# Band matrices of a depthwise convolution, fetched from tap rows in DRAM instead of built by TensorE and ScalarE

**Trace summary.** The page is one execution under the profiler, slowest core; times in us unless marked ns, Lnnn a source line. Parts: engine busy times, 40 slices in busy tenths (PEclk is TensorE's granted clock), DMA queues, the critical chain, the costliest instruction groups (busy, mean ns, idle before and its releaser), DMA issues.

```text
span 581.2 us, 10809 instructions
## 1 busy us (share of the span) xinstructions
PE 505.6 (87%) x3486; PEld 439.4 (76%) x3486; DVE 470.8 (81%) x1150; ACT 351.6 (60%) x843; POOL 242.2 (42%) x125
## 2 busy tenths in 40 slices
PE   3899397856868899889888989988999999999995
PEld 3677275645657678768766878777999999999995
DVE  5887389557978887887788785678999999999995
ACT  2449663955256365446635653654878888888860
POOL 5365155534742553354245425563224243252220
PEclk9999699868989999999999999988999999999998
DMA  7007020202021122022200000101535436333635
GB/s 249 35 5 250 10 74 0 73 0 74 0 74 32 41 72 72 3 69 72 72 0 1 1 1 1 33 2 48 160 92 147 120 93 184 99 99 106 193 91 144
DMA packets 48921, 42.05 MB, mean 72 GB/s; under 512 B 8276, under 2 KB 42656, under 8 KB 48896
## 3 DMA queue, kind: packets, MB, share of 16 engines
q1 hardware_dynamic: 48384, 41.72, 24.5%
q0 software_dynamic: 512, 0.01, 0.1%
HBM read 24.82 MB, written 16.90 MB: 72 GB/s over the span
## 4 chain that ended last, share of the span: by engine, by line
PE 61%; DVE 20%; issue 8%; ACT 5%; POOL 3%; DMA 2%; SPq 1%; DVEq 0%; POOLq 0%; ACTq 0%
PE bank L1063 10%; PE bank L958 10%; PE bank L1065 9%; PE bank L1064 9%; DVE bn L649 5%; PE bank L890 4%; PE bank L1026 4%; PE bank L993 3%; DVE back L625 3%; ACT taps L498 2%; PE bank L1017 2%; PE bank L903 2%; PE bank L1003 2%; PE bank L941 2%; POOL yT L427 2%
## 5 line engine op out<-in xcount | busy, mean ns | idle before, releaser
L505 ACT ACTIVATE band<-bank,edge 128x192 f32<-128x192 f32 x488 | 153.7, 530 | 38.8 <-PE bank L1065 30.5
L460 POOL TENSOR_TENSOR yT<-yT,soft_room 128x2048 f32 (+3 forms) x18 | 67.7, 3762 | 106.2 <-DMA soft_room<-shift_rows 104.8
L1063 PE MATMUL bank<-yT,band 128*128 (+1 forms) x512 | 105.3, 288 | 2.9 <-POOL yT L460 2.9
L1065 PE MATMUL bank<-yT,band 128*128 (+1 forms) x512 | 100.2, 278 | 0.0
L1064 PE MATMUL bank<-yT,band 128*128 (+1 forms) x512 | 96.9, 271 | 0.0
L410 POOL TENSOR_TENSOR band<-yT 128x2048 f32 (+1 forms) x14 | 50.5, 3606 | 110.1 <-ACT yT L518 110.1
L958 PE MATMUL bank<-nt_room,band 128*128 128x256 f32 x352 | 87.8, 390 | 0.5 <-ACT yT L518 0.5
L1063 PEld LDWEIGHTS bank<-yT,band 128*128 128x128 f32 x512 | 78.7, 194 | 4.5 <-issue 3.1
L1065 PEld LDWEIGHTS bank<-yT,band 128*128 128x128 f32 x512 | 79.0, 195 | 0.0
L1064 PEld LDWEIGHTS bank<-yT,band 128*128 128x128 f32 x512 | 78.9, 195 | 0.0
L958 PEld LDWEIGHTS bank<-nt_room,band 128*128 128x128 f32 x352 | 67.6, 198 | 10.0 <-ACT yT L518 0.9
(11 more groups left out here) (115 smaller groups left out, 900.4 us busy)
## 6 DMA issues: line engine op xcount, KB each, us to landing
out<-yT SPq DMA_DIRECT2D x15, 1024.0 KB, 5.8
yT<-in_x SPq DMA_DIRECT2D x10, 1024.0 KB, 5.5
band<-in_x SPq DMA_DIRECT2D x5, 1024.0 KB, 5.5
weights<-table_rows SPq DMA_DIRECT2D x16, 256.0 KB, 3.4
soft_room<-shift_rows SPq DMA_DIRECT2D x16, 128.0 KB, 6.1
band<-in_x SPq DMA_DIRECT2D x2, 512.0 KB, 4.4
out<-yT SPq DMA_DIRECT2D x2, 512.0 KB, 3.8
yT<-book_wide SPq DMA_DIRECT2D x12, 49.0 KB
```

The source lines that it names most:

```text
L460: return pool.tensor_tensor(own, own, shifts[:, u, chans, images].rearrange("p c b -> p b c").unsqueeze(3) .to_broadcast([P, images.stop - ...
L505: ins = nc.scalar.activation(dst, src, ACT.Copy, scale=keep)
L1063: T.matmul(dst[:, c, :, :], band[:, par, ch * KINDS + 1, :], src, start=True, stop=False)
L1065: ins = T.matmul(dst[:, c, :, 0:HG - 1], band[:, par, ch * KINDS, :], src[:, :, 1:HG], start=False, stop=True)
```

**Timings so far.**

| | PE | VectorE | ScalarE | GpSimd | PE clock | DMA share |
|---|---|---|---|---|---|---|
| whole, busy us of 581.2 | 505.6 | 470.8 | 351.6 | 242.2 | | |
| 20 to 165 us | 106.84 | 106.82 | 83.22 | 70.59 | 0.90 | 0.16 |
| 165 to 345 us | 166.21 | 146.67 | 95.01 | 78.03 | 0.99 | 0.13 |
| 345 to 400 us | 47.86 | 36.27 | 26.40 | 25.19 | 0.94 | 0.08 |
| 400 to 576 us | 174.67 | 166.94 | 140.85 | 59.19 | 1.00 | 0.44 |

**Computes.**

```python
# layer 1: attention over channels within heads of 32 channels, after a group norm (32 groups)
p = einsum('oc,bchw->bohw', W_qkv, gn(x)) + b_qkv          # q = k = v = p
att = softmax(einsum('bhdn,bhen->bhde', p, p) * (h*w) ** -0.5)
x = x + einsum('oc,bchw->bohw', W_proj, einsum('bhde,bhen->bhdn', att, p)) + b_proj
# layer 2: depthwise 7 x 7 convolution, padding 3; the taps are drawn from a book of 2048 values
idx = (ch * 1337 + kh * 7919 + kw * 2971 + 3 * 104729) % 2048
weight = codebook[idx] * signs                              # signs alternate by a parity of ch, kh, kw
x = x + conv_depthwise(gn(x), weight) + bias
```

**Change tried.** The book is first copied 14 times into DRAM, and 8 plain DMAs of SyncE, with 4-byte elements, read it in permuted order, in place of GpSimd's 16 indirect ones. 28 DMAs place the taps in DRAM as `taps7`; 4 more copy it, each shifted by one column position, into `taps_win`, so that the band rows of four neighbouring columns of a block are one long row each. The bands then stay float32 and are fetched by 8 DMAs a block, each of 16 partitions with up to 7680 bytes; SyncE issues four of them, ScalarE the other four, once the block two before is convolved. The zeros outside the windows are loaded once for each of the two buffers, with the first fetch. `band` changes its layout: the 128 columns of one matrix lie 48 elements (192 bytes) apart instead of side by side. The three parts, the 0/1 matrices, their products and all band copies are gone. The convolution's result now alternates between two sets of four PSUM banks.

```diff
-        taps = sb("taps", [PARTS * TAPS, C, SLOTS], BF16)
         ident, mask, ones = sb("ident", [P, P]), sb("mask", [P, P]), sb("ones", [P, P])
         squares = sb("squares", [P, 4, C // CH // 32, CH, B])
-        band = sb("band", [P, 2, CB * KINDS, P])
-        work = band[:, :, :, :].rearrange("p a k q -> p (a k q)")
+        band = sb("band", [P, 2, COLS, KINDS, CB])
+        work = band[:, :, :, :, :].rearrange("p a q k c -> p (a q k c)")
...
+        zeros = slab(B // 2, NBLK * WI * REACH * ROWS * CELL // P)
+        ZERO_ROW = CELL * W
         book_wide = nc.dram_tensor("book_wide", (COPIES * BOOK,), F32, kind="Internal").ap()
+        book_turns = nc.dram_tensor("book_turns", (PERM_COPIES, BOOK), F32, kind="Internal").ap()
+        taps7 = nc.dram_tensor("taps7", (NBLK, ROWS, KS, ROWS, KINDS, CB), F32, kind="Internal").ap()
+        zero_row = nc.dram_tensor("zero_row", (ZERO_ROW,), F32, kind="Internal").ap()
+        taps_win = nc.dram_tensor("taps_win", (NBLK, WI, ROWS, REACH, CELL), F32, kind="Internal").ap()
...
-        SPREAD = bank[0:4]
-        CONV = bank[4:8]
+        CONV = [bank[0:4], bank[4:8]]
...
-        def band_columns(par, f):
-            for u in range(2):
-                src = SPREAD[f][:, u * CB * SLOTS:(u + 1) * CB * SLOTS].rearrange("p (k r) -> p k r", r=ROWS)
-                for wo in range(2 * f + u, W, NEAR):
-                    yield band[:, par, :, wo * ROWS:(wo + 1) * ROWS], src, edge[:, wo:wo + 1]
+        def window_load(eng, k, par, groups):
+            for j, first, end in groups:
+                src = taps_win[k, :, :, first - WI * j + KS // 2:end - WI * j + KS // 2, :]
+                dst = band[WI * ROWS * j:WI * ROWS * (j + 1), par, first * ROWS:end * ROWS, :, :]
+                eng.dma_start(dst.rearrange("p q k c -> p (q k c)"), src.rearrange("i r m e -> (i r) (m e)"))\
+                   .then_inc(band_loaded[par], 16)
+        def clipped(lo, hi):
+            return [(j, max(first, lo), min(end, hi)) for j, first, end in WINDOWS if max(first, lo) < min(end, hi)]
+        def sides(lo, hi):
+            return [(j, a, b) for j, first, end in WINDOWS
+                    for a, b in ((lo, min(first, hi)), (max(end, lo), hi)) if a < b]
+        def first_load(eng, par, lo, hi):
+            window_load(eng, par, par, clipped(lo, hi))
+            for j, first, end in sides(lo, hi):
+                dst = band[WI * ROWS * j:WI * ROWS * (j + 1), par, first * ROWS:end * ROWS, :, :]
+                eng.dma_start(dst.rearrange("p q k c -> p (q k c)"), zero_row[0:(end - first) * CELL].partition_broadcast(WI * ROWS))\
+                   .then_inc(band_loaded[par], 16)
+        CUT = 4096 // CELL
+        def first_loads(*cuts):
+            return sum(len(clipped(lo, hi)) + len(sides(lo, hi)) for lo, hi in cuts)
+        FIRST_LOADS = first_loads((0, CUT), (CUT, W)), first_loads((0, W))
...
-            sp.dma_start(perm, perm_d).then_inc(perm_loaded, 16)
+            sp.dma_start(book_turns, book.rearrange("n o -> o n").to_broadcast([PERM_COPIES, BOOK])).then_inc(book_turned, 16)
...
+            sp.wait_ge(book_turned, 16)
+            for turn in range(P // 16):
+                sp.dma_start(book_sb[16 * turn:16 * (turn + 1), :],
+                             bass.AP(book_turns.tensor, PERM_START + PERM_TURN * turn, [[PERM_ROW, 16], [PERM_COL, 16]]),
+                             allow_slow_non_contiguous=True)\
+                  .then_inc(book_gathered, 16)
+            sp.wait_ge(room_zeroed, 1)
+            for dst, words in ((taps7.rearrange("k r d o t c -> (k r d o t c)"), NBLK * ROWS * KS * CELL),
+                               (taps_win.rearrange("k i r m e -> (k i r m e)"), NBLK * WI * ROWS * REACH * CELL),
+                               (zero_row, ZERO_ROW)):
+                sp.dma_start(dst.rearrange("(p n) -> p n", p=P), zeros[:, 0:words // P]).then_inc(pads_zeroed, 16)
             sp.wait_ge(book_signed, 1)
             sp.dma_start(book_wide.rearrange("(k p j) -> p k j", k=COPIES, p=P),
                          book_sb.unsqueeze(1).to_broadcast([P, COPIES, BOOK // P])).then_inc(book_stored, 16)
-            sp.wait_ge(book_stored, 16)
-            sp.wait_ge(room_zeroed, 1)
-            for q in range(PARTS):
+            def place_taps():
+                sp.wait_ge(book_stored, 16)
+                sp.wait_ge(pads_zeroed, 3 * 16)
                 for r in range(ROWS):
-                    src = bass.AP(book_wide.tensor, TAP_START + (KS - 1) * TAP_H, [[TAP_W, KS], [-TAP_H, KS], [1, C]])
-                    sp.dma_start(gathered[q * TAPS + r * KS:q * TAPS + (r + 1) * KS, r + 1:r + 1 + KS, :], src)\
-                      .then_inc(taps_gathered, 16)
+                    for t in range(KS):
+                        kind, ro = (r + 1 + t) // ROWS, (r + 1 + t) % ROWS
+                        src = bass.AP(book_wide.tensor, TAP_START + (KS - 1 - t) * TAP_H + (KS - 1) * TAP_W,
+                                      [[CB, NBLK], [-TAP_W, KS], [1, CB]])
+                        sp.dma_start(taps7[:, r, :, ro, kind, :], src).then_inc(taps_stored, 16)
+            def widen_taps():
+                sp.wait_ge(taps_stored, ROWS * KS * 16)
+                for i in range(WI):
+                    dst, src = taps_win[:, i, :, i:i + KS, :], taps7.rearrange("k r d o t c -> k r (d o t c)")
+                    sp.dma_start(dst.rearrange("k r m e -> k r (m e)"), src).then_inc(wide_stored, 16)
             def load_later(i, turn):
                 sp.wait_ge(x_normed, (i - 2) * CH)
                 load(i, turn)
-            with sp.Fori(0, (B - 4) // 3) as it:
+            load_later(3, 0)
+            place_taps()
+            load_later(4, 1)
+            load_later(5, 2)
+            widen_taps()
+            with sp.Fori(1, (B - 4) // 3) as it:
                 for u in range(3):
                     load_later(it * 3 + (3 + u), u)
             load_later(B - 1, (B - 1) % 3)
-            sp.wait_ge(s_done, B)
-            sp.dma_start(spread.bitcast(U16), spread_d).then_inc(spread_loaded, 16)
+            sp.wait_ge(wide_stored, WI * 16)
+            sp.wait_ge(gram_done, B * 2)
+            first_load(sp, 0, 0, CUT)
+            sp.wait_ge(n_done, B)
+            first_load(sp, 0, CUT, W)
...
+            sp.wait_ge(x1_done[1], B * 2)
+            sp.wait_ge(sq_summed, B)
+            first_load(sp, 1, 0, W)
             def store(k):
                 sp.dma_start(out_v[:, k, :, :], block_of(yT, k).rearrange("p b c h -> p b (c h)")).then_inc(stored, 16)
-            with sp.Fori(0, NBLK // 2 - 1) as it:
-                for u in range(2):
-                    k = it * 2 + u
-                    sp.wait_ge(y_ready, k + 2)
-                    load_shifts(k + 2, u)
-                    sp.wait_ge(sum_ready, k * (CB // QUAD) + CB // QUAD)
-                    load_tables(k + 2, u)
-                    store(k)
+            for k in range(NBLK - 2):
+                sp.wait_ge(y_ready, k + 2)
+                load_shifts(k + 2, k % 2)
+                sp.wait_ge(conv_done, k * (CB // QUAD) + CB // QUAD)
+                window_load(sp, k + 2, k % 2, WINDOWS[0::2])
+                sp.wait_ge(sum_ready, k * (CB // QUAD) + CB // QUAD)
+                load_tables(k + 2, k % 2)
+                store(k)
...
-            def tap_rest(q, piece):
-                left, own = (PARTS - 1 - q) * TAPS, slice(piece * SLOTS // TAP_PIECES, (piece + 1) * SLOTS // TAP_PIECES)
-                part, whole = taps[0:left, :, own].rearrange("p c e -> p e c"), gathered[0:left, own, :]
-                pool.wait_ge(part_ready, q + 1)
-                pool.tensor_tensor(part if q == PARTS - 2 else whole, whole, part, ALU.subtract).then_inc(rest_ready, 1)
             pool.wait_ge(fixed_ready, 1)
             power(0)
-            pool.wait_ge(consts_loaded, N_CONST * 16)
-            pool.wait_ge(perm_loaded, 16)
-            for j in range(BOOK // P):
-                if j == GATHERS_FIRST:
-                    power(1)
-                pool.indirect_dma_start(book_sb[:, j:j + 1], None, book,
-                                        bass.IndirectOffsetOnAxis(ap=perm[:, j:j + 1], axis=0))\
-                    .then_inc(book_gathered, 16)
-            pool.wait_ge(book_gathered, BOOK // P * 16)
+            pool.wait_ge(book_gathered, P // 16 * 16)
             pool.tensor_scalar(book_sb[:, TAP_0 % 2::2], book_sb[:, TAP_0 % 2::2], -1.0, None, ALU.mult)\
                 .then_inc(book_signed, 1)
+            power(1)
             power(2)
             square(0, first=True)
-            pieces = [(q, piece) for q in range(PARTS - 1) for piece in range(TAP_PIECES)]
-            for i in range(3, 3 + len(pieces)):
-                power(i)
-                tap_rest(*pieces[i - 3])
-                square(i - 2)
-            with pool.Fori(3 + len(pieces), B) as i:
+            with pool.Fori(3, B) as i:
                 power(i)
                 square(i - 2)
...
```

(136 more changed lines are left out.)

**Effect.** Slower: a run takes 22.8% more time than it did.

The changed kernel takes 714.67 us (median of four runs, 713.23 to 715.15) against 582.03 us for the kernel before in the same comparison: a ratio of 1.2281, 95% interval 1.2243 to 1.2319. The profiled execution has a span of 713.3 us, 132.1 us longer than before (581.2).

A forecast was written before the change was run, and what follows sets the result against it. It took a cross-engine chain per image to bound attention, and nearly full TensorE and VectorE the convolution. 581.6 us less 30 (attention), 0 (transition) and 2 (convolution) gave 550 us, range 536 to 605.

The forecast's parts named there:

- the strongest way to slower: Convolution: weight loads of columns 192 bytes apart double, a block takes 20.8 us, kernel near 694 us; slower in all 0.28.
- a weight load at 192 bytes keeps its pace: Convolution: loads keep pace with the products despite the stride, so TensorE takes about 10.4 us a block without spreads.
- The attention stage gives 30 us of 37: Attention stage: 37 us lost to gathers, tap copies and subtractions leave the compute engines; 30 us counted as won.
- The passage from attention to block 1 counted as 0: Transition: some 8 us of VectorE band copies go, the second band buffer's load takes about 12 us; counted 0.
- VectorE's 11.2 us a block leave only 2 us to win in the convolution: Convolution: VectorE needs 11.2 us a block and has only some 7 us of waits to win; counted -2 us.
- The band loads fit: Convolution: band loads add 1 MB a block to 1.4 MB in 11.2 us, fitting at the 300 GB/s seen.

**Why the prediction was wrong.**

The main cause of the 132 us is the layout of the band buffer that the new DMAs ask for. The 128 columns of a band matrix lie 192 bytes apart, and with its float32 weight load of 128 columns a TensorE pass then takes 217 ns, where it took 112 ns with the columns side by side. TensorE has 96 passes in a block, so a block takes 20.9 us, where it took 11.6 in the kernel before with its spread products. It was shown in both directions: with the changed kernel's loads reading columns side by side, and nothing else touched, the time fell from 714.67 to 567.79 us; with the old kernel's loads reading them 192 bytes apart it rose from 580.31 to 732.21 us (one run).

The forecast was 550 us, in a range that ended at 605. It named a weight load slowed to twice its time by the new distance as the strongest way to slower, put at 694 us. Point by point:

1. **The step that failed: a weight load at 192 bytes keeps its pace.** The sum took TensorE at 10.4 us a block, where 20.9 were measured, and the forecast gave every way to slower together a chance of 0.28. The profile had the warning: loads and products ran at the same pace, so the load had no slack at all. It had no row of a load with distant columns, and there the range should have reached to both outcomes. The block of 20.8 us that the doubled load was said to give was right to 0.1. Its 694 us was 21 low, and 18 of these come from its base of 550, where the kernel with columns side by side takes 568.
   In the Trainium skill, "SBUF — State Buffer", section "Door 1: The DMA port swizzle", says that SBUF has 16-byte lines, that an access which crosses to a new line pays, and that at least two hits in a line are needed for full bandwidth. By that rule a distance of 8 bytes is free and 192 is not, and the runs agree: 118 ns and 217 ns a pass. The same section of the Trainium skill counts four float32 as the free distance. Four elements, 16 bytes, took 233 ns here, and the measurement decides.
   "TensorE: Matmul & The Clock Gate" of the Trainium skill, section "LDWEIGHTS", puts a load at its columns divided by 1.2, in ns, which gives an estimate of 107 ns for 128 columns. That fits the 112 ns a pass with the columns side by side; the 217 ns at 192 bytes are twice the estimate, and the measurement decides.

2. **The attention stage gives 30 us of 37: right in mechanism, too low.** It gave 38.2 us (the last normalisation at 306.0 instead of 344.2), and the images follow each other in 19.9 us from the first on. So the gathers, tap copies and subtractions were together the whole loss, and the many small DMAs that replace them cost nothing there; what each of them cost was not tried. The clock took nothing, it gave: from 20 to 165 us the granted clock rose from 0.90 to 1.00, and what part of the 38.2 us that is stays open.

3. **The passage from attention to block 1 counted as 0: wrong.** It became 30.8 us longer. Some 8 us of band copies were to go and the fetch of the second band buffer, 3.1 MB, to take about 12 us, a rate of some 260 GB/s. The fetch is issued from 363.1 to 373.2 us and lands at 393.24, 30 us. From 363 to 393 us the DMA engines are all busy (share 1.02), but move only 151 GB/s, and 1.4 of the 4.5 MB are other transfers. In the kernel with loads side by side TensorE stood for 29.7 us before block 1; with the zeros of that fetch left out, 13.5 us, and the kernel took 552.12 instead of 567.79 us. Of the 30.8 us, 4.7 came before block 0, which starts 42.5 us after the last normalisation and not 37.8. There the shifts landed in DRAM 6.5 us after their issue (336.54 to 342.99) and not 1.6, most likely held up by the first fetch on the same queue; no run separates this.

4. **VectorE's 11.2 us a block leave only 2 us to win in the convolution: right in direction, too low.** With loads side by side the stretch from block 1 to the end took 174.3 us, against 180.5 before, so 6.2 us were won. From 400 to 550 us VectorE was then 97% busy and made up 37% of the chain that ended last, TensorE 27%. So even without the slow loads the freed TensorE and ScalarE time would have brought little. But the 11.2 us are no floor of VectorE's own work: three of its operations follow each other in 1.93 us when GpSimd rests, which is 7.7 us a block, and the rest is one operation a block that lasts 3.0 to 4.6 us instead of 0.7 while GpSimd adds the shifts.

5. **The band loads fit: right, but closely.** With loads side by side the DMA engines are 0.95 busy at 199 GB/s from 400 to 550 us, and TensorE waited for a band load once, for 1.4 us. The 300 GB/s that was assumed is not reached by this mix of transfers.

In the run with loads side by side, which stands for the kernel without the failed step, the time is 567.79 us, 18 above the forecast. Against the forecast it won 9 us more in the attention stage and 4 more in the convolution, and lost 30 in the passage; the remaining 1 us is about the difference between profiled executions and medians.

**What to carry to other kernels.**

When a DMA-friendly layout puts the columns of a stationary operand 16 bytes or more apart in float32, look for the price before anything else: here a pass of 112 ns took 233 ns at 16 bytes and 217 ns at 192, with a moving side of only 128 columns and a load that had no slack. Look at what engine sets a stage before counting freed time on another, and at what that engine's long operations overlap with: here VectorE would have taken most of it, and about a third of VectorE's busy time was GpSimd's adds holding it up. And price a one-time fetch by where it can start and by the rate that its own shape reaches, not by its bytes at the best rate in the profile.

**What the hardware showed that was not expected.**

- The time of a pass with its weight load is a step and not a slope: 112 ns side by side and 118 at 8 bytes, then 233 at 16 bytes and 217 at 192. Why 16 bytes is slower than 192 was not tried.
- The fetch of the second band buffer, to 16 partitions a transfer, goes with full DMA engines at half the rate: a share of 1.02 at 151 GB/s, while the kernel before moved 126 GB/s with a share of 0.45 in its convolution. Without the zeros, all of which come from one row in DRAM, it was still a share of 0.97 at 171 GB/s (363 to 377 us). So that one shared row isn't the whole reason; which part the 16 partitions have and which part the others is open.
- Band loads into the buffer beside the one that TensorE reads, within 211 GB/s of DMA traffic, left its passes at 110 ns (420 to 440 us, loads side by side).
- A VectorE operation that reads two SBUF operands and overlaps with GpSimd's add of the shifts is held until the add is over. Of the kernel before, from 405 to 570 us, each of the 13 adds goes with one such operation of 3.0 to 4.6 us instead of 0.7, which ends 0.54 to 0.56 us after the add; with loads side by side it was the same for the 13 adds from 399.65 us on. Moving the adds off GpSimd was not tried.
